# Graph-convolution layers: exponentials in PSUM, delta not turned in two of three layers, rows turned as float32r copies

### What does this kernel compute?

```python
def _layernorm(x, axis=-1, eps=1e-05):
    m = jnp.mean(x, axis=axis, keepdims=True)
    v = jnp.var(x, axis=axis, keepdims=True)
    return (x - m) / jnp.sqrt(v + eps)
...
            u = jnp.einsum('bid,bjd->bij', h, h) / temper
            a = jax.nn.softmax(u, axis=-1)
            delta = a * adjacency_matrix
            attn = delta / (jnp.sum(delta, axis=-1, keepdims=True) + 1e-10)
            hl = h @ wl.T + b_l
            hs = h @ ws.T + b_s
            hr = h @ wr.T + b_r
            diag_a = jnp.diagonal(attn, axis1=1, axis2=2)
            ctx = jnp.einsum('bij,bjd->bid', attn * upper, hl) + diag_a[..., None] * hs + jnp.einsum('bij,bjd->bid', attn * lower, hr)
            mean = ctx.mean(-1, keepdims=True)
            var = ctx.var(-1, keepdims=True)
            o = (ctx - mean) / jnp.sqrt(var + LN_EPS) * g + beta
            return (jax.nn.relu(o), None)
...
    h = jnp.maximum(_layernorm(x, axis=-1), 0.0)
    x = x + _L0_gnn_ref(h, adj, ...)
...
    h = jnp.maximum(_layernorm(x, axis=-1), 0.0)
    x = x + _L3_gnn_ref(h, adj, ...)
```

### What does the change do?

A new flag, bounded, is true for the layers whose rows are normalised (stage 0 and the first layer of stage 3, 64 of 96 passes). There the exponential takes no row maximum. The exponentials are written back over the scores in PSUM, in every layer, and VectorE reads them there. The score matrix is symmetric, so in bounded layers delta turned is made by VectorE as exponentials times a turned adj, which is loaded from a new input, and GpSimd cuts the turned adj to its upper, lower and diagonal parts one graph ahead; the transposes of delta go. All graphs' rows but the first of a stage are turned from a float32r tile, filled by a DMA from the normalised rows or from memory, and are normalised in the middle of the pass ahead of their own, where before it was at the end of the pass ahead of that. The order of work on VectorE, ScalarE, GpSimd and the DMA queue changes with it.

```diff
-Layer = namedtuple("Layer", "index src biases gamma beta residual dst norm")
+Layer = namedtuple("Layer", "index src biases gamma beta residual dst norm bounded")
...
+    def squares(tensor):
+        return tensor[:].rearrange("p t (s n) -> p (t s) n", n=P)
...
-                    sp.dma_start(h_sb[:], rows(of(b).src, b % graphs)).then_inc(h_loaded, 16)
+                    sp.dma_start(h_r[:].bitcast(F32), rows(of(b).src, b % graphs)).then_inc(h_loaded, 16)
+            def move_h(b):
+                if b >= total or not of(b).norm:
+                    return
+                sp.wait_ge(h_ready, 2 * b)
+                sp.wait_ge(ht_ready, 2 * b)
+                sp.dma_start(h_r[:].bitcast(F32), h_sb[:]).then_inc(h_moved, 16)
...
+            def load_adjt(b):
+                if b >= bounded:
+                    return
+                wait(sp, dt_stored, 3 * (b - 1))
+                sp.dma_start(adjt_sb[b % 2][:], rows(adj_t, b % graphs)).then_inc(adjt_loaded[b % 2], 16)
...
             for b in range(total):
+                if b + 1 < total:
+                    load_adj(b + 1)
+                move_h(b + 1)
                 if b + 2 < total and of(b + 2).norm:
                     load_front(b + 2)
                 elif b + 2 == total and following < len(handover.sources):
                     sp.wait_ge(h_ready, 2 * (total - 1))
                     handover.load_rows(sp, following)
-                if b + 1 < total:
-                    load_adj(b + 1)
+                load_adjt(b + 2)
                 if b > 0:
                     store(b - 1)
                     load_res(b + 1)
...
+            def mask_adjt(b):
+                if b >= bounded:
+                    return
+                pool.wait_ge(adjt_loaded[b % 2], 16 * (b // 2 + 1))
+                wait(pool, dt_stored, 3 * (b - 1))
+                wait(pool, diag_made, 2 * (b - 1))
+                for to, sign in ((adjt_upper[b % 2], 1), (adjt_lower[b % 2], -1)):
+                    pool.affine_select(out=to[:], in_=squares(adjt_sb[b % 2])[:, 0:4:3], compare_op=ALU.is_gt, fill=0.0,
+                                       base=0, pattern=[[0, RT], [-sign, P]],
+                                       channel_multiplier=sign).then_inc(adjt_masked, 1)
+                pool.affine_select(out=adjt_eye[b % 2][:], in_=squares(adjt_sb[b % 2])[:, 0:4:3],
+                                   compare_op=ALU.is_equal, fill=0.0, base=0, pattern=[[0, RT], [-1, P]],
+                                   channel_multiplier=1).then_inc(adjt_masked, 1)
...
             for b in range(total):
-                for n in range(2):
-                    split_proj(b, n)
+                split_proj(b, 0)
+                if of(b).bounded:
+                    split_dt(b)
+                split_proj(b, 1)
                 make_denom(b)
                 split_proj(b, 2)
-                split_dt(b)
+                if not of(b).bounded:
+                    split_dt(b)
                 split_proj(b, 3)
+                mask_adjt(b + 1)
                 if b > 0:
                     scale_rows(b - 1)
                     shift_rows(b - 1)
+                post_power(b)
...
             def normalise(b):
                 if b == total and following < len(handover.sources):
-                    act.wait_ge(ht_ready, 2 * total)
+                    act.wait_ge(h_moved, 16 * (total - 1))
                     handover.normalise(act, following)
                 if b >= total or not of(b).norm:
                     return
                 act.wait_ge(pre_made, b)
-                wait(act, ht_ready, 2 * b)
+                if b == 1:
+                    act.wait_ge(ht_ready, 2)
+                wait(act, h_moved, 16 * (b - 1))
                 for t in range(RT):
                     nc.scalar.activation(h_sb[:, t], x_sb[:, t], ACT.Relu, bias=pre_shift[:, t:t + 1],
                                          scale=pre_rstd[:, t:t + 1]).then_inc(h_ready, 1)
...
             def exponentials(b):
-                act.wait_ge(max_steps, 2 * b + 2)
                 wait(act, denom_steps, 2 * b)
-                for t in range(RT):
-                    nc.scalar.activation(exp_sb[:, t], u_ps[:, t], ACT.Exp, bias=neg_max[:, t:t + 1], scale=scale,
+                if of(b).bounded:
+                    act.wait_ge(u_ready, b + 1)
+                else:
+                    act.wait_ge(max_steps, 2 * (b - bounded) + 2)
+                for t in range(RT):
+                    nc.scalar.activation(u_ps[:, t], u_ps[:, t], ACT.Exp,
+                                         bias=0.0 if of(b).bounded else neg_max[:, t:t + 1], scale=scale,
                                          accum_out=exp_sum[:, t:t + 1]).then_inc(exp_made, 1)
...
             for b in range(total):
                 exponentials(b)
-                for n in range(3):
-                    split_proj(b, n)
-                split_dt(b)
+                split_proj(b, 0)
+                if of(b).bounded:
+                    split_dt(b)
+                split_proj(b, 1)
+                normalise(b + 1)
+                split_proj(b, 2)
+                if not of(b).bounded:
+                    split_dt(b)
                 split_proj(b, 3)
                 if b > 0:
                     post_normalise(b - 1)
                 if b + 1 < total:
                     split_ht(b + 1)
-                if b + 2 <= total:
-                    normalise(b + 2)
...
             def maxima(b):
+                if of(b).bounded:
+                    return
                 dve.wait_ge(u_ready, b + 1)
                 nc.vector.tensor_reduce(row_max[:], u_ps[:], AX, ALU.max).then_inc(max_steps, 1)
...
             def weigh(b):
                 handover.wait_loaded(dve, layers[0].index, adj_loaded, b)
-                for t in range(RT):
-                    dve.wait_ge(exp_made, 2 * b + t + 1)
-                    nc.vector.tensor_tensor_reduce(delta[:, t], exp_sb[:, t], adj_sb[:, t], 1.0, 0.0, ALU.mult,
+                dve.wait_ge(exp_made, 2 * b + 2)
+                for t in range(RT):
+                    nc.vector.tensor_tensor_reduce(delta[:, t], u_ps[:, t], adj_sb[:, t], 1.0, 0.0, ALU.mult,
                                                    ALU.add, delta_sum[:, t:t + 1]).then_inc(delta_made, 1)
             def weigh_end(b):
-                dve.wait_ge(delta_made, 2 * b + 2)
-                for t in range(RT):
-                    nc.vector.tensor_tensor_reduce(diag_junk[:, t], delta[:, t, t * P:(t + 1) * P], ident[:], 1.0, 0.0,
-                                                   ALU.mult, ALU.add, diag[:, t:t + 1]).then_inc(diag_made, 1)
+                if not of(b).bounded:
+                    dve.wait_ge(delta_made, 2 * b + 2)
+                for t in range(RT):
+                    square = slice(t * P, (t + 1) * P)
+                    left, right = ((u_ps[:, t, square], adjt_eye[b % 2][:, t]) if of(b).bounded else
+                                   (delta[:, t, square], ident[:]))
+                    nc.vector.tensor_tensor_reduce(diag_junk[:, t], left, right, 1.0, 0.0, ALU.mult, ALU.add,
+                                                   diag[:, t:t + 1]).then_inc(diag_made, 1)
...
             def store_dt(b):
-                dve.wait_ge(dt_ready, b + 1)
+                if of(b).bounded:
+                    dve.wait_ge(exp_made, 2 * b + 2)
+                    dve.wait_ge(adjt_masked, 3 * b + 3)
+                    wait(dve, dt_split, b)
+                    exp = squares(u_ps)
+                    nc.vector.tensor_tensor(delta_t[:, 0], exp[:, 0:4:3], adjt_upper[b % 2][:], ALU.mult).then_inc(dt_stored, 1)
+                    nc.vector.tensor_tensor(delta_t[:, 1], exp[:, 0:4:3], adjt_lower[b % 2][:], ALU.mult).then_inc(dt_stored, 1)
+                    nc.vector.tensor_tensor(delta_t[:, 2], exp[:, 1:3], squares(adjt_sb[b % 2])[:, 1:3],
+                                            ALU.mult).then_inc(dt_stored, 1)
+                    return
...
             pre_norm(1)
             store_proj(0, 0)
             for b in range(total):
-                weigh(b)
-                store_proj(b, 1)
-                weigh_end(b)
-                store_proj(b, 2)
-                store_dt(b)
+                if of(b).bounded:
+                    store_dt(b)
+                    store_proj(b, 1)
+                    weigh(b)
+                    weigh_end(b)
+                    store_proj(b, 2)
+                else:
+                    weigh(b)
+                    store_proj(b, 1)
+                    weigh_end(b)
+                    store_proj(b, 2)
+                    store_dt(b)
                 for n in range(3, 3 * RT):
                     store_proj(b, n)
-                if b + 2 <= total:
-                    pre_norm(b + 2)
                 invert_sums(b)
                 if b + 1 < total:
                     split_ht(b + 1)
+                if b + 2 <= total:
+                    pre_norm(b + 2)
```

(89 more changed lines are left out.)

### Where does the old version spend its time?

How to read it: one execution, slowest core, us unless ns; L and a number is a source line. 1 busy time by engine, 2 the same in 40 slices (tenths; PEclk the granted TensorE clock), 3 DMA queues, 4 the chain that set the end, 5 groups by cost and what they waited for, 6 DMA issues and landing times. The chain is left out here.

```text
span 3116.4 us, 75437 instructions
## 1 busy us (share of the span) xinstructions
PE 3037.7 (97%) x24768; PEld 2803.5 (90%) x24768; DVE 2411.0 (77%) x8059; ACT 1984.4 (64%) x5779; POOL 1987.7 (64%) x2261
## 2 busy tenths in 40 slices
PE   8999998999999999799999999989999999999998
PEld 8999997788888887688888888879999999999998
DVE  6888887788888887677777777767778777777777
ACT  4444443898988988788888888854444443333333
POOL 5777776334444343577777777757777776666665
PEclk9999999999999999899999999989999999999999
DMA  4222222677777776555555555542222222222222
GB/s 136 94 94 88 86 88 90 227 252 251 251 248 249 253 251 236 195 200 202 206 205 202 207 200 200 202 158 63 69 68 68 69 63 76 88 94 94 93 94 77
DMA packets 303411, 474.29 MB, mean 152 GB/s; under 512 B 24496, under 2 KB 196784, under 8 KB 303024
## 3 DMA queue, kind: packets, MB, share of 16 engines
q1 hardware_dynamic: 303024, 469.47, 44.7%
HBM read 168.17 MB, written 75.50 MB: 78 GB/s over the span
## 5 line engine op out<-in xcount | busy, mean ns | idle before, releaser
L1289 ACT ACTIVATE l_probs<-l_neg_scores,l_neg_max 128x256 f32<-128x256 f32 x1536 | 766.8, 505 | 9.5 <-DVE l_neg_max L1467 5.4
L1467 DVE CUSTOM_DVE_ANT_0 l_neg_scores<-l_s_ps,l_sbias 128x256 f32<-128x256 f32 x1536 | 568.8, 419 | 137.6 <-PE l_s_ps L1668 137.6
L492 POOL TENSOR_TENSOR l_proj_lo<-l_proj,l_proj_hi 128x384 fp32r<-128x384 f32 x384 | 399.7, 1041 | 293.2 <-ACT l_proj_hi L557 293.1
L673 DVE TENSOR_TENSOR l_proj<-l_proj_ps,l_bias 128x384 f32<-128x384 f32 x576 | 319.3, 554 | 209.9 <-PE l_proj_ps L790 206.5
L790 PE MATMUL l_proj_ps<-l_w_hi,l_ht_hi 128*128 128x384 f32 x1728 | 403.5, 341 | 0.0
L790 PE MATMUL l_proj_ps<-l_w_lo,l_ht_hi 128*128 128x384 f32 x1728 | 393.0, 335 | 0.0
L790 PE MATMUL l_proj_ps<-l_w_hi,l_ht_lo 128*128 128x384 f32 x1728 | 392.9, 334 | 0.0
L1680 PEld LDWEIGHTS l_m_ps<-l_ident_r,l_probs_r 128*128 128x128 f32 x3072 | 299.1, 141 | 50.6 <-issue 36.8
L1477 DVE COPY l_probs_t<-l_m_ps 128x512 f32<-128x512 f32 x448 | 301.7, 685 | 55.1 <-PE l_m_ps L1680 50.8
L557 ACT CAST l_proj_hi<-l_proj 128x384 fp32r<-128x384 f32 x384 | 196.3, 511 | 230.9 <-DVE l_proj L673 230.9
L1680 PE MATMUL l_m_ps<-l_ident_r,l_probs_r 128*128 128x128 f32 x3072 | 332.0, 247 | 3.8 <-DMA l_probs_r<-l_probs 3.8
(11 more groups left out here) (149 smaller groups left out, 7526.7 us busy)
## 6 DMA issues: line engine op xcount, KB each, us to landing
l_probs_r<-l_probs SPq DMA_DIRECT2D x768, 256.0 KB, 2.7
graph_adj<-in_adj SPq DMA_DIRECT2D x160, 256.0 KB, 4.4
graph_x<-x SPq DMA_DIRECT2D x96, 384.0 KB, 3.9
x<-graph_out SPq DMA_DIRECT2D x95, 384.0 KB, 3.3
l_res<-x SPq DMA_DIRECT2D x64, 384.0 KB, 4.2
l_h_r<-graph_h SPq DMA_DIRECT2D x62, 384.0 KB, 3.1
graph_x<-in_x SPq DMA_DIRECT2D x32, 384.0 KB, 4.4
l_res<-in_x SPq DMA_DIRECT2D x32, 384.0 KB, 3.8
```

The lines of the kernel that those rows point to most:

```text
L492: pool.tensor_tensor(proj_lo[:, m, t], proj[:, m, t], proj_hi[:, m, t].bitcast(F32), ALU.subtract).then_inc(proj_split, 1)
L673: nc.vector.tensor_tensor(proj[:, m, t], proj_ps[n % 2][:, 0:D], bias[:, b // graphs * mats + ORDER[m]], ALU.add).then_inc(proj_stored, 1)
L1289: nc.scalar.activation(probs[u % 2][:, n, t], neg_scores[u % 2][:, n, t], ACT.Exp, bias=neg_max[b % 2][:, head, t:t + 1], scale=-1.0, accu ...
L1467: nc.vector.tensor_tensor_reduce(neg_scores[u % 2][:, n, t], s_ps[n][:, t], sbias[b % 2][:, t], -scale, LARGE, ALU.add, ALU.min, neg_max[b ...
```

### How fast was the old version?

| | |
|---|---|
| time, median of 3 | 3122.57 us |
| the profiled execution, its own time | 3118.07 us |
| its span in the profile | 3116.4 us |
| TensorE matmul busy | 3037.7 us (97%) |
| VectorE busy | 2411.0 us (77%) |
| ScalarE busy | 1984.4 us (64%) |
| GpSimd busy | 1987.7 us (64%) |

### What did the forecast say?

TensorE was taken to bound the graph-convolution layers. Savings of 44 and 19 us, 63 us at most, less 19 and 6 us taken back, gave 38 us net, so about 3085 us, range 3057 to 3113.

### Did it help?

The edit saved 1.5% of the run time.

The kernel after takes 3075.11 us (median of 4 runs, 3074.16 to 3077.0) where the kernel before takes 3122.56 us (median of 4): a ratio of 0.9848, interval 0.9831 to 0.9866, 47.5 us less. The prediction was 3085 us, 3057 to 3113.

What follows compares the result with a forecast made beforehand.

Steps and rivals of the forecast that it cites:

- TensorE as the limit: Graph-convolution layers: TensorE is busy for all 400 us of the stretch shown, 16.0 us a graph, and sets the pace.
- Delta's turns and their wait: TensorE, 64 bounded of 96 graphs: dropping delta's four transposes and the wait ahead saves 0.69 us a graph, 44 us.
- The last layer: Unbounded layer: the new VectorE order likely eats the 0.2 us gain a graph, so 6 us is taken back.
- Turns of h in float32r: TensorE: six transposes of h take 0.62 us instead of 0.82 us, 0.2 us on some 94 graphs, 19 us saved.
- Late evictions and late copies: Bounded layers: third tile's eviction some 0.4 us late, h's copy about on time; 0.3 us on 64 graphs, 19 us lost.
- GpSimd's masks: GpSimd: three masks of the turned adj, at 0.41 us each, fit in its idle time.
- The gross gain: Graph-convolution layers: delta's turns with their wait, 44 us, and cheaper turns of h, 19 us, together 63 us at most.
- the losses: Taken back from the gain: 19 us on 64 graphs for lateness and 6 us in the unbounded layer.

### Why was the prediction right, and where its steps were off?

The forecast was 38 us less, with TensorE as the limit; 47.5 us were measured, inside the range. The direction and the limit were right. The main cause is that work left TensorE's stream, the turns of delta above all: with turns of delta and row maxima put back in every layer and the rest of the change kept, the kernel took 3096.5 us instead of 3075.1 us, so 21 us of the 47 are that part's. Two smaller parts came beside it, some 12 us by a wait that went and some 10 us by the cheaper turns of h. Together these are 43 us; the remaining 4 us are within what one kernel's times spread (3083 to 3094 us in one of the runs), and stay open. The terms were these.

- **TensorE as the limit.** It was busy for 400 of 400 us of a stretch of stage 0 before and for 399 after, while a pass went from 15.94 to 15.20 us.
- **Delta's turns and their wait: forecast 0.69 us on the 64 passes of the layers whose rows are normalised, 44 us.** The length was about right, but it was two things. The turns are 0.46 us, on those 64 passes. The wait of 0.2 us was present in stage 0 and in the last layer, and not in the first layer of stage 3 but for a few passes, so it had to be read in each layer and not carried over from stage 0. It does not go with the turns: with nothing changed but the exponentials left in PSUM, the kernel before became 11.5 us faster (ratio 0.9961), and TensorE's wait for the delta product fell from 20.9 to 6.5 us over the span.
- **The last layer: forecast to lose its gain of 0.2 us to the new order, 6 us taken back.** This step failed in its sign. Its passes went from 15.96 to 15.66 us, 0.11 us of it by the turns of h and the rest by the wait. The new order cost nothing there: with it and without it, in two kernels that both had the exponentials in PSUM and turned h in float32, the mean pass was 15.77 us. The forecast had counted the delta products at their old cost and overlooked that one of the two took 1.23 us where its twin took 0.42 us, in the trace of the kernel before, because GpSimd was in an operation on SBUF when it started. Reading the exponentials from PSUM made both 0.42 us.
- **Turns of h in float32r: forecast 0.2 us on 94 passes, 19 us.** Mis-sized: it is 0.11 us, some 10 us. The 0.2 us came from two merged matmul durations (0.82 and 0.62 us), which run on after the next product has started; the step from the first weight load of the turn to that of the next product says 0.72 against 0.61 us. Turned in float32 from the copied tile, the passes were 0.09 to 0.12 us longer.
- **Late evictions and late copies: forecast 0.3 us on each of 64 passes, 19 us.** The two mechanisms are there, but rare. Past the first pass of a stage the eviction was late, by 0.84 us, only in the three passes where VectorE also splits a weight matrix (1.35 us). The copy of h came late in 13 of 62 passes, 6.3 us of waiting of the weight loads in all. Together about 8 us. Without the copy no pass of stage 0 was late, but each was 0.09 us longer.
- **GpSimd's masks: forecast to fit in its idle time, at no cost.** This step failed in the first pass of each stage. Elsewhere they fit: GpSimd is busy for 357 of 400 us of stage 0, and TensorE has no wait for it there. But in the first pass VectorE waited 2.4 and 2.5 us for the masks, and TensorE 2.4 and 2.2 us for the bank that VectorE emptied after them. The first passes of stage 0 and stage 3 grew by 2.3 and 1.6 us over the kernel before.

The gross gain was thus forecast too high (63 us, where the pass lengths give 52 us) and the losses too high as well (25 us, where about 8 us of late passes are seen, 4 of which the kernel before had too, and 4 us in the first passes). The two errors partly cancelled, and that the forecast came as near as it did was in part luck.

The Trainium skill, page "SBUF — State Buffer", section "Who interferes with whom", states that a VectorE instruction with two SBUF inputs contends with a GpSimd instruction that reads SBUF, and that one with at most one SBUF input outside the 2-port modes doesn't. The traces agree: 1.23 us with two SBUF inputs beside a GpSimd subtraction, 0.42 us with one input in PSUM beside the same subtraction, and 0.417 to 0.420 us for all 52 products between 100 and 500 us once one input was in PSUM. That GpSimd is the cause is shown by timing: all 79 products of the kernel before that took 1.21 us or more started within 0.34 us after the start of a GpSimd subtraction and ended 0.27 to 0.29 us after its end, and none of the 113 others started with a GpSimd operation under way. No run here took the GpSimd operation away.

### What carries over to other kernels?

Where one engine has no gap, size a change by the step between the starts of that engine's loads on either side of the part that goes, in each stage for itself, and not by merged durations, which hold latency that overlaps with the next work. Look at the minimum and maximum of a VectorE group as well as its mean: a group of equal shapes that runs at 0.42 and at 1.23 us has a neighbour in its way, and an input left in PSUM can move it out of that way. A copy that only serves to make a cheaper format should be checked against no copy: here it bought 0.09 us a pass and gave nearly all of it back in 13 late passes. Look at the first pass of a loop by itself: work prepared one pass ahead has no pass ahead of it there, and here the two first passes grew by 3.9 us, which no steady pass shows.

### What did the runs show of the hardware?

- A VectorE product of two 128x256 float32 tiles took 0.42 us, or 1.21 to 1.24 us when both were in SBUF and a GpSimd operation of about 1.0 us on SBUF was under way at its start (79 of 192 products of the kernel before). One that started just before such an operation kept its 0.42 us (75 of the other 113). With one input in PSUM none of 192 was above 0.43 us, beside the same GpSimd work.
- Six 128x128 turns on TensorE took 0.72 us in float32 and 0.61 us in float32r up to the next product, so the format changes 15% of a turn in this stream and not more.
- ScalarE's exponential of 128x256 took 0.37 us without a bias tile and 0.44 us with one, both with input and output in PSUM (kernel after in stage 0, and the kernel with the turned delta put back); with a bias tile and its output in SBUF it took 0.46 us (kernel before). Writing over the scores costs ScalarE nothing.
- After TensorE had waited 2.19 us in the first pass of stage 3 (until 2074.26 us) its granted clock read 0.50, the level of 1.2 GHz, from 2075.3 to 2078.2 us, and a triple of weight loads took 0.97 us instead of 0.53 us. After waits of 1.20 and 2.44 us in the first pass of stage 0 the clock stayed at 1.00 and the triples at about 0.53 us.
